# Interleaved head columns for stacked q and k, and cross-attention's V and output projection spread by halves over four tiles

**Profile.** One profiled execution on the slowest core, in us unless ns is written; L12 is line 12 of the kernel. 1 busy time (PEld: TensorE's weight loads), 2 busy tenths in 40 slices (PEclk: granted clock), 3 DMA queues, 4 the chain that ended last, 5 costly groups with the idle time before them and its releaser, 6 DMA issues. The chain is left out here.

```text
span 1996.3 us, 41195 instructions
## 1 busy us (share of the span) xinstructions
PE 1440.7 (72%) x15112; PEld 986.1 (49%) x15285; DVE 1278.7 (64%) x3068; ACT 810.5 (41%) x1170; POOL 723.3 (36%) x635
## 2 busy tenths in 40 slices
PE   3998368776738454688889889888447667753997
PEld 2666134444427343466666556565324444432665
DVE  5887246656647532678778778787426566663775
ACT  1332235544411111455555556555226445531331
POOL 4678202222424110234454444544400233223565
PEclk9999679888975556899999999999868778775998
DMA  1222464665425304213123033030055755542231
GB/s 42 59 79 64 89 93 105 117 114 118 100 83 163 95 6 87 38 38 44 33 55 44 27 51 54 12 44 12 28 95 105 108 137 117 92 84 77 85 89 59
DMA packets 204946, 146.70 MB, mean 73 GB/s; under 512 B 18724, under 2 KB 177667, under 8 KB 204772
## 3 DMA queue, kind: packets, MB, share of 16 engines
q1 hardware_dynamic: 204260, 143.43, 34.1%
q0 software_dynamic: 512, 0.85, 0.2%
HBM read 70.51 MB, written 26.74 MB: 49 GB/s over the span
## 5 line engine op out<-in xcount | busy, mean ns | idle before, releaser
L1922 POOL TENSOR_TENSOR l_attn_p_lo<-l_attn_prob,l_attn_p_hi 64x1024 f16<-64x1024 f32 x64 | 184.6, 2884 | 384.3 <-ACT l_attn_p_hi L2020 384.3
L535 DVE TRANSPOSE_TENSOR_REDUCE l_xattn_mt<-l_xattn_score 128x32 f32<-128x1024 f32 x128 | 159.2, 1244 | 168.2 <-PE l_xattn_score L683 166.7
L491 ACT ACTIVATE l_xattn_prob<-l_xattn_score 128x1024 f32<-128x1024 f32 x128 | 130.9, 1023 | 250.8 <-PE l_xattn_score L698 250.8
L427 POOL TENSOR_SCALAR l_xattn_var_eps<-l_xattn_mv 128x8 f32<-128x8 f32 x16 | 8.3, 520 | 415.7 <-DVE l_xattn_mv L581 415.7
L2011 ACT ACTIVATE l_attn_prob<-l_attn_score 128x1024 f32<-128x1024 f32 x64 | 65.5, 1023 | 169.2 <-PE l_attn_score L2238 169.2
L2205 PE MATMUL l_attn_bank<-l_attn_wv,l_attn_xT 128*128 128x512 f32 x256 | 132.1, 598 | 1.7 <-issue 1.2
L2254 PE MATMUL l_attn_score<-l_attn_v_hi,l_attn_p_hi 128*128 128x65 f16 x896 | 90.2, 196 | 58.2 <-issue 47.3
L2276 PE MATMUL l_attn_extra<-l_attn_wo,l_attn_oT 128*128 128x128 f32 x1024 | 129.4, 279 | 3.3 <-ACT l_attn_oT L2001 2.5
L2020 ACT ACTIVATE l_attn_p_hi<-l_attn_score 64x1024 f16<-64x1024 f32 x128 | 130.3, 1018 | 1.6
L2276 PEld LDWEIGHTS l_attn_extra<-l_attn_wo,l_attn_oT 128*128 128x128 f32 x1024 | 120.4, 192 | 19.1 <-issue 15.7
L683 PE MATMUL l_xattn_score<-q_st,k_st 128*64 128x256 f16 x1024 | 97.0, 321 | 45.1 <-DMA k_st<-l_xattn_k_lo 29.1
(11 more groups left out here) (354 smaller groups left out, 3841.8 us busy)
## 6 DMA issues: line engine op xcount, KB each, us to landing
l_xattn_x<-after_l_attn SPq DMA_DIRECT2D x16, 512.0 KB
l_xattn_c<-in_ctx_dram SPq DMA_DIRECT2D x16, 512.0 KB, 12.0
q_st<-l_xattn_q_hi SPq DMA_DIRECT2D x128, 64.0 KB
k_st<-l_xattn_k_hi SPq DMA_DIRECT2D x32, 256.0 KB, 7.6
l_xattn_x_res<-after_l_attn SPq DMA_DIRECT2D x16, 512.0 KB, 4.0
l_xattn_num<-l_xattn_av SPq DMA_DIRECT2D x32, 256.0 KB, 3.3
l_xattn_rec<-l_xattn_recs SPq DMA_DIRECT2D x64, 128.0 KB
after_l_xattn<-l_xattn_y SPq DMA_DIRECT2D x16, 512.0 KB, 8.2
```

What stands on the lines that cost most here:

```text
L491: nc.scalar.activation(prob[:, t2, :], score[t2][:, :, :].rearrange("p a c -> p (a c)"), ACT.Exp)\
L535: nc.vector.tensor_reduce(mt[:, :], score[t2][:, :, :].rearrange("p a (c q) -> p (a c) q", q=32), AX.X, ALU.max, apply_transpose=True).the ...
L1922: nc.gpsimd.tensor_tensor(p_lo[64:128, t2, :, 1, :], prob[64:128, t2, :, :], p_hi[64:128, t2, :, 1, :], ALU.subtract).then_inc(p_lo1_ok, 1)
```

**Old kernel.**

| | before |
|---|---|
| time, median of 3 runs | 2010.17 us (2002.83 to 2025.02) |
| the profiled execution's own time | 1998.02 us |
| its span, first to last instruction | 1996.3 us |
| PE / PEld busy | 1440.7 / 986.1 us (72% / 49%) |
| DVE busy | 1278.7 us (64%) |
| ACT busy | 810.5 us (41%) |
| POOL busy | 723.3 us (36%) |
| mean granted clock of PE | 0.853 of full speed |
| bytes moved by the hardware queue | 143.43 MB, 34.1% of 16 DMA engines' span |

**Reference program.**

```python
def _L0_xattn_ref(q, k, v, Wq, bq, Wk, bk, Wv, bv, Wo, bo):
    ...
    qw = q @ Wq + bq
    kw = k @ Wk + bk
    vw = v @ Wv + bv
    qh = qw.reshape(B, Tq, H, HD)
    kh = kw.reshape(B, Tk, H, HD)
    vh = vw.reshape(B, Tk, H, HD)
    logits = jnp.einsum('bqhd,bkhd->bhqk', qh, kh) * scale
    logits = jnp.where(causal, logits, -jnp.inf)
    attn = jax.nn.softmax(logits, axis=-1)
    out = jnp.einsum('bhqk,bkhd->bqhd', attn, vh).reshape(B, Tq, D)
    return out @ Wo + bo
...
x = _layernorm(x + _L0_xattn_ref(x, ctx_1024, ctx_1024, ...), axis=-1)
...
x = _layernorm(x + _L1_xattn_ref(x, ctx_1024, ctx_1024, ...), axis=-1)
```

**Modification.** The columns of q and k are ordered differently within the 128 partitions (`h` is now the fastest index of q, `d` the slowest, where `d` is the index within a head's 8 and `f`, `h` count the heads by four). Each q transfer therefore reads every fourth of the 128 partitions and writes every fourth of 32, where it read 32 adjacent partitions and wrote 8 adjacent ones; number and size of the transfers stay. Latent attention takes the same order. In cross-attention, V's two halves are made at r = 4 and 5 and evacuated at r = 5 and 6 behind exp, the output projection's halves run at r = 6 and 7, and DVE adds the second residual half and takes the statistics at r = 0 of the next group.

```diff
+Q_FROM, Q_ORDER = "k (f h d) -> k d f h", "k (d f h) -> k d f h"
+K_FROM, K_ORDER = "k (f h d) -> k d h f", "k (d h f) -> k d h f"
...
-                perm = "k (f h d) -> k h d f"
...
                 for h4 in range(4):
                     for part, src in enumerate(PARTS[0]):
-                        r = 32 * part + 8 * h4
-                        sp.dma_start(q_st[r:r + 8, u, :, h4, :], src[32 * h4:32 * h4 + 32, :])\
-                          .then_inc(q_placed[u], DMA)
+                        own = slice(32 * part + h4, 32 * part + 32, 4)
+                        sp.dma_start(q_st[own, u, :, h4, :], src[h4:P:4, :]).then_inc(q_placed[u], DMA)
...
-                    if X_T < r <= V + 1 and not is_last(n):
+                    if X_T < r <= V and not is_last(n):
                         for h in range(2):
                             evacuate(n + 1, ni, nu, r - 1, h)
...
                     exp(t, r % 2)
+                    if r in (V + 1, V + 2) and not is_last(n):
+                        evacuate(n + 1, ni, nu, V, r - V - 1)
...
+                    if r == 0 and positive(n - 1):
+                        residual(n - 2, 1)
                     if not (is_last(n) and r == T - 1):
                         row_max(t + 1, (r + 1) % 2)
+                    if r == 0 and positive(n - 1):
+                        for h in range(2):
+                            half_stats(n - 2, h)
+                        moments(n - 2)
...
                         elif r == OUT + 1:
-                            for h in range(2):
-                                residual(n - 1, h)
-                            for h in range(2):
-                                half_stats(n - 1, h)
-                            moments(n - 1)
+                            residual(n - 1, 0)
...
-                    for h in range(2):
-                        if r <= V and not is_last(n):
-                            prepare(n + 1, ni, nu, r, h)
-                        if r == OUT and positive(n):
-                            project_o(n - 1, h, after_v=not is_last(n))
+                    if r <= V + 1 and not is_last(n):
+                        for h in range(2) if r < V else (r - V,):
+                            prepare(n + 1, ni, nu, min(r, V), h)
+                    if r >= OUT and positive(n):
+                        project_o(n - 1, r - OUT, after_v=not is_last(n))
```

More of the change, by code:

```diff
@@ L290, in _ @@
                 scale = float(HD) ** -0.5
-                perm = "k (f h d) -> k h d f"
[L292 to L298, removed]
+                nc.vector.tensor_scalar(wq_p[:, :].rearrange(Q_ORDER, h=4, f=4),
+                                        wq[:, :].rearrange(Q_FROM, h=4, f=4), scale, None, ALU.mult).then_inc(w_ready, 1)
+                nc.vector.tensor_copy(wk_p[:, :].rearrange(K_ORDER, h=4, f=4),
+                                      wk[:, :].rearrange(K_FROM, h=4, f=4)).then_inc(w_ready, 1)
+                for n, f, order, source in ((0, scale, Q_ORDER, Q_FROM), (1, 1.0, K_ORDER, K_FROM)):
+                    nc.vector.tensor_scalar(rows_p[0:1, n, :].rearrange(order, h=4, f=4),
+                                            rows[0:1, n, :].rearrange(source, h=4, f=4), f, None, ALU.mult)\
                       .then_inc(w_ready, 1)
@@ L450, in _ @@
             deviations(GROUPS - 1)
-        X_T, Q, C_T, K, V, NONE, OUT = range(T - 1)
+        X_T, Q, C_T, K, V, _, OUT = range(T - 1)
         @block.scalar
@@ L610, in _ @@
             run_groups(dve, group)
+            residual(GROUPS - 2, 1)
+            for h in range(2):
+                half_stats(GROUPS - 2, h)
+            moments(GROUPS - 2)
             reciprocals(GROUPS - 1, GROUPS // 2 - 1, 1)
@@ L1809, in _ @@
                     nc.vector.memset(neg_half[:, :], -0.5).then_inc(cleared, 1)
-                    perm = "k (f h d) -> k h d f"
                     dve.wait_ge(w_loaded, 10 * DMA)
                     scale = float(LATENT) ** -0.5
[L1813 to L1816, removed]
+                    nc.vector.tensor_scalar(wq_p[:, :].rearrange(Q_ORDER, h=4, f=4),
+                                            wq[:, :].rearrange(Q_FROM, h=4, f=4), scale, None, ALU.mult).then_inc(b_ready, 1)
+                    nc.vector.tensor_scalar(rows_p[0:1, 0, :].rearrange(Q_ORDER, h=4, f=4),
+                                            rows[0:1, 0, :].rearrange(Q_FROM, h=4, f=4), scale, None, ALU.mult)\
                       .then_inc(b_ready, 1)
@@ L1830, in _ @@
                     dve.wait_ge(w_cols, 2)
[L1831 to L1834, removed]
+                    nc.vector.tensor_copy(wk_p[:, :].rearrange(K_ORDER, h=4, f=4),
+                                          score[0][:, 0, 0:P].rearrange(K_FROM, h=4, f=4)).then_inc(b_ready, 1)
+                    nc.vector.tensor_copy(rows_p[0:1, 1, :].rearrange(K_ORDER, h=4, f=4),
+                                          score[0][0:1, 1, 0:P].rearrange(K_FROM, h=4, f=4)).then_inc(b_ready, 1)
                     nc.vector.tensor_copy(bo_all[:, :], score[1][:, 0, 0:P]).then_inc(b_ready, 1)
@@ L1879, in place @@
                         for part, src in enumerate(PARTS[0]):
-                            r = 32 * part + 8 * h4
-                            sp.dma_start(q_st[r:r + 8, u, :, h4, :], src[32 * h4:32 * h4 + 32, :]).then_inc(placed[u], DMA)
+                            own = slice(32 * part + h4, 32 * part + 32, 4)
+                            sp.dma_start(q_st[own, u, :, h4, :], src[h4:P:4, :]).then_inc(placed[u], DMA)
             def load_residual(n, i, u):
```

**Outcome.** Run time went down by 4.7%.

The change makes the kernel faster: 1919.57 us (median of 4 runs, 1909.47 to 1926.16) against 2013.45 us for the kernel before on the same chip, a ratio of 0.9528 with a 95% interval of 0.9457 to 0.9600, or 94 us. Ratios leave out executions over 1.5% slower than a kernel's fastest, which the medians keep, so a ratio need not be the quotient of two medians.

What follows compares the result with a forecast made beforehand. The prediction took the seam between two groups in cross-attention, where PE waits for k queued behind q, to set the pace; savings of 22 + 9 + 5 + 8 = 44 us gave 1966 us, range 1930 to 2004.

Steps and rivals of the forecast that it cites:

- the brake: Cross-attention's q transfers: each writes 64 KB into 8 adjacent partitions, slowing the queue to 55 to 85 GB/s, with k transfers queued behind.
- the size of the wait for k: Cross-attention seams between groups, stage starts left out: PE's waits were counted at 31 us, of which about 22 should go.
- The half-speed stretch behind the wait: PE after its idle time at cross-attention seams: shorter idle spares part of the half-speed stretch, estimated at 5 us.
- Stage starts: Starts of three stages that place q and k: about 3 us saved at each, 9 in all.
- V's evacuation behind exp: ACT in cross-attention: exp's hold of about 1.6 us vanishes, 22 us over 14 groups; 8 counted, since waits for k may lengthen.
- The moved residual and statistics: DVE in cross-attention: moving them leaves the same work on DVE and was counted as nothing.
- The rival of a slower end: Strided q transfers take 0.2 us longer each, 2.4 us in each of 16 seams and starts: about 2045 us; slower by over 1%: 0.07.

**Why the prediction was right in direction and forecast half of the gain.**

**The main cause.** Most of the gain comes from where q's transfers write: the kernel stacks q and k for each group of 8 tiles by transfers, q's first, and k's queued behind them. With the columns and q's transfers changed alone the kernel took 1931.97 us against 2007.65 (76 us, where the whole change took 94); with only the writes spread, reads left as they were, 1942.86; with only the reads spread, 2021.00 (ratio 1.0027), no faster than before. At the start of the first cross-attention the last k transfer landed 12.1 us after its issue before, and 6.8 us after it once the writes were spread. The prediction took the writes into 8 adjacent partitions for the brake, and rightly.

**The step that failed** was the size of the wait for k. The prediction counted 31 us at the 14 seams, where PE ends one group of tiles and waits to score the next, and expected 22 of them to go; 55 us were there and 51 went. It had added only idle time that the profile put down to the k transfer. At 6 of the 14 seams the same wait stands under "issue", which tells no releaser. Three of them, in the timeline of the kernel before (the bracket is PE's idle time and its releaser):

```profile
292.61 1.01 PE L678 MATMUL l_xattn_score<-causal,ident_b 128*128 128x512 bf16 x2 [3.61 <-issue]
...
1557.82 1.06 PE L683 MATMUL l_xattn_score<-q_st,k_st 128*64 128x256 f16 x8 [6.16 <-issue]
...
1761.70 1.06 PE L683 MATMUL l_xattn_score<-q_st,k_st 128*64 128x256 f16 x8 [8.11 <-issue]
```

They are the next group's first scores, as at the other seams. The last k transfer ahead of the second one was issued at 1546.13 us (the timeline's row, then the transfer view's, with its time to landing):

```profile
1546.13 0.61 SPq L347 DMA_DIRECT2D k_st<-l_xattn_k_lo  x1
...
k_st<-l_xattn_k_lo SPq DMA_DIRECT2D x1, 256.0 KB, 11.6
```

So it landed at about 1557.7 us, 0.1 us before those scores. All six make 24 us (3.61 + 3.33 + 1.04 + 1.74 + 6.16 + 8.11), which with the 31 gives 55. With the columns and q's transfers changed alone both kinds went: 4 us are left over all 14 seams, the longest 1.29. That the "issue" ones go with the others, and the landing just ahead of one of them, shows that they were the same wait. The time from the exp of a group's tile 6 to that of its tile 7, in which this wait lies, added over both cross-attentions shrank by 60 us (129.0 to 69.4), where 22 for the wait and 5 for the clock had been forecast.

**The half-speed stretch behind the wait** was to become shorter, and that was forecast at 5 us. Three stretches around one seam of the kernel before show it (columns: stretch, length, busy us of PE, PEld, DVE, ACT, POOL, granted clock, DMA share, GB/s):

```profile
400.00:406.00 6.00, 4.59 (x95) 3.62 (x96) 2.89 (x6) 2.56 (x4) 0.00 (x0) 1.00 1.04 106
406.00:412.00 6.00, 0.00 (x0) 0.00 (x0) 0.50 (x1) 0.38 (x1) 0.00 (x0) 0.81 1.12 174
412.00:418.00 6.00, 3.40 (x41) 1.61 (x46) 3.68 (x10) 1.02 (x1) 0.00 (x0) 0.50 0.56 157
```

The granted clock is 1.00 (2.4 GHz) before the idle 6 us, falls in them, and is 0.50 (1.2 GHz) behind them. With the columns and q's transfers changed alone some 51 of the 60 us were idle time (55 less the 4 that stayed); the 9 that are left fit this slow stretch, but that was not measured by itself. Over the two cross-attentions the granted clock rose from 0.90 and 0.81 to 0.94 and 0.90. At the same seam, whose scores begin at 391.10 us there, it still fell, to 0.63 from 397 to 403 us, behind 5.01 us in which PE was idle after these scores, before its transposes of their maxima; the profile puts that idle time under "issue", and its cause stays open.

**Stage starts**, where PE waits for the first k of a stage, were forecast at 3 us each, 9 in all. With the columns and q's transfers changed alone the three waits for the first k fell from 17.4, 17.1 and 18.2 us to 11.4, 11.0 and 12.9: 17 us. A landing earlier by 5 to 6 us, not 3, was the mis-sized term.

**V's evacuation behind exp** was forecast at 8 us, with the warning that it may only lengthen the wait for k. The warning was right. With V put back ahead of exp and all else changed, the step from tile 4 to 5 took 25 us more and that from 6 to 7 28 us less, and PE's idle time at the seams fell from 32 to 5 us; in the traces about 2 us remain. The times (ratio 0.9599 with V put back, 0.9528 with the whole change) have overlapping intervals and don't resolve it. With the new order of work but the old transfers the kernel gained only 10 us (ratio 0.9948), because the tiles' gain turned into waiting for k: PE's idle time at the seams rose from 55 to 108 us.

**The moved residual and statistics** were counted as nothing, "the same work on DVE". The rows speak against that: the work is the same, but what waits behind it is not. DVE's rows at a seam of the kernel before (start, us busy, engine, line, operation, count):

```profile
372.33 1.25 DVE L535 TRANSPOSE_TENSOR_REDUCE l_xattn_mt<-l_xattn_score 128x32 f32<-128x1024 f32 x1 [4.55 <-PE l_xattn_score L683]
373.51 1.25 DVE L568 TENSOR_TENSOR l_xattn_y<-l_xattn_proj,l_xattn_x_res 128x512 f32<-128x512 f32 x2
374.68 1.62 DVE L575 BATCH_NORM_STATS2 l_xattn_stats<-l_xattn_y 128x6 f32<-128x128 f32 x8
376.46 0.64 DVE L581 BATCH_NORM_AGGREGATE l_xattn_mv<-l_xattn_stats 128x2 f32<-128x6 f32 x8 [0.15 <-DVE l_xattn_stats L575]
377.01 0.18 DVE L543 TENSOR_REDUCE l_xattn_mc<-l_xattn_mt_ps 64x32 bf16<-64x64 f32 x1
```

And at a seam after the change, in the same view:

```profile
349.88 1.25 DVE L537 TRANSPOSE_TENSOR_REDUCE l_xattn_mt<-l_xattn_score 128x32 f32<-128x1024 f32 x1 [4.49 <-PE l_xattn_score L691]
351.06 0.65 DVE L570 TENSOR_TENSOR l_xattn_y<-l_xattn_proj,l_xattn_x_res 128x512 f32<-128x512 f32 x1
352.86 0.22 DVE L545 TENSOR_REDUCE l_xattn_mc<-l_xattn_mt_ps 64x32 bf16<-64x64 f32 x1 [1.15 <-PE l_xattn_mt_ps L699]
```

Before, 3.4 us of other work stood between the first tile's maximum and its spread (372.33 to 377.01); after it is 0.65 us and a wait for PE (349.88 to 352.86). The statistics now delay the next tile instead. Two traces tell what that came to: the columns and q's transfers changed alone, and the same with the output halves and the moved statistics, V still ahead of exp. From PE's transposes of the first tile's maxima to their spread on DVE, added over the 16 groups, it took 36 us in the first and 8 in the second; at the second tile, where the statistics now lie, 7 and 26. The step from tile 7 to 0 became 29 us shorter, as much as that delay, and the step from 0 to 1 9 us longer; with the other steps 20 us of the two cross-attentions remain. No run had the moved statistics without the output halves, and in the times the two kernels' intervals overlap (0.9625 and 0.9599), so what the statistics gave the whole kernel stays open.

**The rival of a slower end**, strided partitions making q's transfers longer, did not come: SP's issue of one of them fell from 666 to 606 ns in the median, and k landed earlier. (Its 2.4 us in each of 16 places would have given 2010 + 38 = 2048 us, not 2045.)

**What to carry to other kernels.**

Where small transfers are written into few adjacent partitions, look at GB/s against the DMA engines' busy share while they are issued: half busy at a low rate was here a backlog that the next transfer paid for, and a reordering of columns spread the writes at no cost in work. When adding up a wait, take every occurrence of the instruction that waits, those that the profile puts under "issue" too, and compare the step of the loop with one in which nothing waits. A gain in tiles that end in a wait for a transfer is worth what the transfer's own chain leaves of it; test it with the transfer both slow and fast.

**What the runs showed of the hardware that was not expected.**

SP's issue of one q transfer (64 KB, 32 partitions read) has a median of 666 ns when 32 adjacent partitions are read, and of 606 ns when every fourth of 128 is, whether the writes are narrow or spread. With narrow writes the shorter issue brought nothing (ratio 1.0027); with spread writes it goes with the step from 1942.86 to 1931.97 us, whose ratios' intervals overlap slightly (0.9637 to 0.9702 and 0.9601 to 0.9649). Why the read side changes the issue was not tried.
